# Expert weights split by GpSimd during attention and kept in DRAM, token rows gathered six tiles ahead

### Which function is being tuned?

```python
def _L0_ffn_ref(x, ln1_g, ln1_b, in_proj_w, in_proj_b, out_proj_w, out_proj_b, ln2_g, ln2_b, router_w, router_b, w1, b1, w2, b2):
    ...
    attn = jax.nn.softmax(scores, axis=-1)
    ao = jnp.einsum('bhqk,bkhd->bqhd', attn, v).reshape(B, S, D)
    ao = ao @ out_proj_w.T + out_proj_b
    x = x + ao
    xm = _ln(x, ln2_g, ln2_b).reshape(B * S, D)
    logits = xm @ router_w.T + router_b
    probs = jax.nn.softmax(logits, axis=-1)
    topw, topi = jax.lax.top_k(probs, K)
    topw = topw / jnp.sum(topw, axis=-1, keepdims=True)
    combine = jnp.zeros((T, E), xm.dtype).at[jnp.arange(T)[:, None], topi].add(topw)
    out = jnp.zeros_like(xm)
    for e in range(E):                       # 8 experts, w1 192x768, w2 768x192
        h = jax.nn.gelu(xm @ w1[e] + b1[e], approximate=False)
        y = h @ w2[e] + b2[e]
        out = out + combine[:, e:e + 1] * y
    return x + out.reshape(B, S, D)
```

### What was edited?

Each expert weight matrix is loaded, scaled and split by GpSimd in the block of the first attention (`ExpertHalves`), with loads and stores by SyncE, and the halves are stored in DRAM. In dispatch SyncE loads the halves of all experts into two SBUF tensors, `w1s` and `w2s`, ahead of the stores of the token rows; ScalarE and VectorE no longer split anything there. In the slots the gathered rows have eight buffers instead of four, and GpSimd issues the gather of slot n + 6 before the scatter of slot n. In the second half of a slot's weights the order of the halves is (z f n) instead of (f z n). In `attention` a local name is changed from ROW to KEYS.

```diff
@@ -1751,7 +1751,13 @@
             r = 64 * e + 32
             copy(q2[r:r + 1, 2 * j + gi, b * T:(b + 1) * T], bank[r:r + 1, 0:T]).then_inc(mc[e], 1)
 
+        halves = ExpertHalves(c, ctx) if experts else None
         with nc.Block() as block:
+            @block.sync
+            def _(sp):
+                if experts:
+                    halves.load(sp)
+
             @block.gpsimd
             def _(pool):
                 pool.tensor_copy(idh[:, :], c.const("ident")).then_inc(init, 1)
@@ -1761,7 +1767,10 @@
                 pool.wait_ge(init, 4)
                 for e in range(2):
                     r = slice(64 * e, 64 * e + 64)
-                    pool.tensor_copy(last[r, :, :, e], kT[r, :, ROW:NT:T]).then_inc(init, 1)
+                    pool.tensor_copy(last[r, :, :, e], kT[r, :, KEYS:NT:T]).then_inc(init, 1)
+                if experts:
+                    pool.wait_ge(init, 6)
+                    halves.split(pool)
 
             @block.tensor
             def _(pe):
...
             qkv(c, name + "_qkv", w_qkv, b_qkv, q2, kT, v)
-            attention(c, name, q2, kT, v, aT)
+            attention(c, name, q2, kT, v, aT, experts=name == "att0")
         project(ctx, aT)
...
@@ -2166,17 +2175,89 @@
 def spare_rows(c):
 
     c.token_rows = c.nc.dram_tensor("token_rows", (NT, ROW), F16, kind="Internal").ap()
+    c.w1_halves = c.nc.dram_tensor("expert_w1_halves", (EXPERTS, 2, D, FF), F16, kind="Internal").ap()
+    c.w2_halves = c.nc.dram_tensor("expert_w2_halves", (128, EXPERTS, 2, NF * D), F16, kind="Internal").ap()
+    c.b1_halves = c.nc.dram_tensor("expert_b1_halves", (EXPERTS, 2, FF), F16, kind="Internal").ap()
     c.expert_out = c.nc.dram_tensor("expert_out", (2 * NT + 128, D), F32, kind="Internal").ap()
 
 
-def moe_dispatch(c, blob, cw, eid, goes, comes):
+class ExpertHalves:
+
+
+
+
+    def __init__(self, c, ctx):
+        self.c = c
+        self.w_in = c.sb(ctx, "expert_w_in", [128, 2, FF * D // 128])
+        self.w_halves = c.sb(ctx, "expert_w_halves", [128, 2, 2, FF * D // 128], F16)
+        self.b_in = c.sb(ctx, "expert_b_in", [EXPERTS, FF])
+        self.b_halves = c.sb(ctx, "expert_b_halves", [EXPERTS, 2, FF], F16)
+        self.loaded = [c.sem(f"expert_w_loaded{k}") for k in range(2)]
+        self.stored = [c.sem(f"expert_w_stored{k}") for k in range(2)]
+        self.scaled, self.high, self.low = (c.sem("expert_w_" + q) for q in ("scaled", "high", "low"))
+        self.b_loaded, self.b_stored = c.sem("expert_b_loaded"), c.sem("expert_b_stored")
+        self.matrices = [(w, e) for w in range(2) for e in range(EXPERTS)]
+
+    def load(self, sp):
+        c = self.c
+
+        def store(n):
+            w, e = self.matrices[n]
+            sp.wait_ge(self.low, n + 1)
+            for z in range(2):
+                if w == 0:
+                    dst = c.w1_halves[e, z].rearrange("r n -> (r n)").rearrange("(p n) -> p n", p=128)
+                else:
+                    dst = c.w2_halves[:, e, z, :]
+                sp.dma_start(dst, self.w_halves[:, n % 2, z, :]).then_inc(self.stored[n % 2], 16)
+
+        N = len(self.matrices)
+        for n, (w, e) in enumerate(self.matrices):
+            if n >= 2:
+                sp.wait_ge(self.low, n - 1)
+            if w == 0:
+                src = c.ins["L0_ffn_w1"][e].rearrange("r n -> (r n)").rearrange("(p n) -> p n", p=128)
+                sp.dma_start(self.w_in[:, n % 2, :], src).then_inc(self.loaded[n % 2], 16)
+            else:
+                sp.dma_start(self.w_in[:, n % 2, :].rearrange("p (f n) -> p f n", f=NF),
+                             c.ins["L0_ffn_w2"][e].rearrange("(f p) n -> p f n", p=128)).then_inc(self.loaded[n % 2], 16)
+            if n == 1:
+                sp.dma_start(self.b_in[:, :], c.ins["L0_ffn_b1"]).then_inc(self.b_loaded, 16)
+            if n:
+                store(n - 1)
+        store(N - 1)
+        sp.wait_ge(self.low, N + 1)
+        sp.dma_start(c.b1_halves, self.b_halves[:, :, :]).then_inc(self.b_stored, 16)
+        for k in range(2):
+            sp.wait_ge(self.stored[k], 32 * (N // 2))
+        sp.wait_ge(self.b_stored, 16)
+
+    def split(self, pool):
+        N = len(self.matrices)
+        for n in range(N + 1):
+            if n < N:
+                pool.wait_ge(self.loaded[n % 2], 16 * (n // 2 + 1))
+                if n >= 2:
+                    pool.wait_ge(self.stored[n % 2], 32 * (n // 2))
+                w, high, low = self.w_in[:, n % 2, :], self.w_halves[:, n % 2, 0, :], self.w_halves[:, n % 2, 1, :]
+            else:
+                pool.wait_ge(self.b_loaded, 16)
+                w, high, low = self.b_in[:, :], self.b_halves[:, 0, :], self.b_halves[:, 1, :]
+            pool.tensor_scalar(w, w, W_SCALE, None, ALU.mult).then_inc(self.scaled, 1)
+            pool.wait_ge(self.scaled, n + 1)
+            pool.tensor_copy(high, w).then_inc(self.high, 1)
+            pool.wait_ge(self.high, n + 1)
+            pool.tensor_tensor(low, w, high, ALU.subtract).then_inc(self.low, 1)
+
+
+def moe_dispatch(c, w1s, w2s, cw, eid, goes, comes):
 
 
 
 
     nc = c.nc
     E = EXPERTS
-    W1, W2 = 4 * FF, 2 * NF * D
+    W2 = 2 * NF * D
     with ExitStack() as ctx:
         st = c.sb(ctx, "moen_st", [128, NTILE, 6])
         mv = c.sb(ctx, "moen_mv", [128, NTILE, 2])
...
@@ -2236,46 +2306,39 @@
                 sp.dma_start(row[:, :], c.ins["L0_ffn_router_w"]).then_inc(r_in, 16)
                 sp.dma_start(w[DH:DH + 1, 1, :], c.ins["L0_ffn_router_b"].rearrange("(a n) -> a n", a=1)
                              ).then_inc(r_in, 16)
+                for k, z in ((0, 0), (2, 1)):
+                    sp.dma_start(w1s[:, :, k * FF:(k + 1) * FF], c.w1_halves[:, z, 0:128, :].rearrange("e p n -> p e n")
+                                 ).then_inc(w_in, 16)
+                for k, p, z in ((1, 0, 0), (1, 64, 1), (3, 0, 0)):
+                    sp.dma_start(w1s[p:p + 64, :, k * FF:(k + 1) * FF],
+                                 c.w1_halves[:, z, 128:D, :].rearrange("e p n -> p e n")).then_inc(w_in, 16)
+                sp.dma_start(w2s[:, :, 0:W2], c.w2_halves.rearrange("p e z n -> p e (z n)")).then_inc(w_in, 16)
                 for e in range(E):
-                    s = e % 2
-                    if e == 2:
-                        sp.wait_ge(zero, 3)
-                        view = c.token_rows.rearrange("(i p) d -> p i d", p=TT)
-                        for k in range(G3):
...
-                    if e >= 2:
-                        sp.wait_ge(w_low, 4 * (e - 1))
-                        sp.wait_ge(w_high, 4 * (e - 1))
-                    else:
-                        sp.wait_ge(b_set, 1)
-                    w1 = c.ins["L0_ffn_w1"][e]
-                    sp.dma_start(w1f[:, s, 0, :], w1[0:128, :]).then_inc(w_in[s][0], 16)
-                    for p in (0, 64):
-                        sp.dma_start(w1f[p:p + 64, s, 1, :], w1[128:D, :]).then_inc(w_in[s][0], 16)
-                    sp.dma_start(w2f[:, s, :, :], c.ins["L0_ffn_w2"][e].rearrange("(f p) n -> p f n", p=128)
-                                 ).then_inc(w_in[s][1], 16)
-                    for p in (64, 96):
-                        sp.dma_start(b1f[p:p + 1, s, :], c.ins["L0_ffn_b1"][e:e + 1, :]).then_inc(w_in[s][2], 16)
-                    sp.dma_start(blob[:, e, W1 + W2:].bitcast(F32), c.ins["L0_ffn_b2"][e:e + 1, :].broadcast_to((128, D))
-                                 ).then_inc(b_in, 16)
-                sp.wait_ge(b_in, 16 * E)
+                    sp.dma_start(w2s[:, e, W2:].bitcast(F32), c.ins["L0_ffn_b2"][e:e + 1, :].broadcast_to((128, D))
+                                 ).then_inc(w_in, 16)
+                sp.wait_ge(zeroed, 1)
+                for z, p in enumerate((64, 96)):
+                    sp.dma_start(w1s[p:p + 1, :, 3 * FF:4 * FF],
+                                 c.b1_halves[:, z, :].rearrange("(a e) n -> a e n", a=1)).then_inc(w_in, 16)
+                sp.wait_ge(zero, 3)
+                view = c.token_rows.rearrange("(i p) d -> p i d", p=TT)
+                for k in range(G3):
+                    sp.wait_ge(high, 2 * k + 2)
+                    sp.wait_ge(low, k + 1)
+                    sp.dma_start(view[:, 3 * k:3 * k + 3, :], rows[0:TT, 3 * k:3 * k + 3, :]).then_inc(rows_out, 16)
+                sp.wait_ge(w_in, 16 * (E + 8))
                 sp.wait_ge(rows_out, 16 * G3)
 
             @block.gpsimd
             def _(pool):
-                pool.memset(b1f[64:128, :, :], 0.0).then_inc(b_set, 1)
-                pool.wait_ge(b_set, 1)
                 pool.memset(xT[DH:DH + 1, :, :, :], 1.0).then_inc(ones_row, 1)
                 pool.wait_ge(ones_row, 1)
+                pool.memset(w1s[64:128, :, 3 * FF:4 * FF], 0.0).then_inc(zeroed, 1)
+                pool.wait_ge(zeroed, 1)
                 pool.memset(rows[:, :, 448:ROW], 0.0).then_inc(zero, 1)
                 for n, at in enumerate((448, 480)):
                     pool.wait_ge(zero, n + 1)
```

(109 more changed lines are left out.)

3 lines of the change are left out of this document (removed).

### What does the profiler show before the change?

How to read it: one execution, slowest core, us unless ns; L and a number is a source line. 1 busy time by engine, 2 the same in 40 slices (tenths; PEclk the granted TensorE clock), 3 DMA queues, 4 the chain that set the end, 5 groups by cost and what they waited for, 6 DMA issues and landing times. The chain is left out here.

```text
span 1994.9 us, 35648 instructions
## 1 busy us (share of the span) xinstructions
PE 1500.4 (75%) x13740; PEld 1117.2 (56%) x13740; DVE 1375.3 (69%) x2930; ACT 1074.7 (54%) x1862; POOL 315.6 (16%) x396
## 2 busy tenths in 40 slices
PE   5899993954499849599998504888059599998596
PEld 5888992954366627464445503877047454445274
DVE  6988984798457545649994676776465559993466
ACT  7988992322545326347985425555000438894365
POOL 0000000002567210120000102776000220000100
PEclk9999995876558759698997656999578789997598
DMA  4111001000000010000000333111100000000100
GB/s 128 37 49 33 2 1 44 1 4 1 1 1 1 7 30 1 9 1 1 2 2 5 104 96 110 55 57 52 65 13 0 10 1 2 2 2 4 30 1 32
DMA packets 44499, 49.78 MB, mean 25 GB/s; under 512 B 11000, under 2 KB 37334, under 8 KB 44332
## 3 DMA queue, kind: packets, MB, share of 16 engines
q1 hardware_dynamic: 38354, 32.61, 5.8%
q0 software_dynamic: 3840, 9.18, 1.5%
q10 hardware_dynamic: 2138, 5.72, 1.2%
HBM read 38.32 MB, written 9.19 MB: 24 GB/s over the span
## 5 line engine op out<-in xcount | busy, mean ns | idle before, releaser
L1879 DVE TENSOR_REDUCE att_max<-banks 104x1 f32<-104x512 f32 (+1 forms) x480 | 296.0, 682 | 15.4 <-PE banks L1794 11.3
L1914 ACT ACTIVATE att_p<-banks 104x514 f32<-104x514 f32 (+1 forms) x480 | 261.8, 599 | 35.6 <-PE banks L1837 25.5
L332 PE MATMUL banks<-tok_wT,feature_halves 128*128 128x192 f16 x2592 | 228.0, 248 | 23.4 <-DVE feature_halves L358 12.3
L332 PEld LDWEIGHTS banks<-tok_wT,feature_halves 128*128 128x128 f16 x2592 | 216.0, 99 | 32.4 <-DVE feature_halves L358 18.1
L1853 PE MATMUL banks<-att_p,att_v 104*32 104x257 f32 (+1 forms) x1920 | 163.1, 413 | 0.6
L1837 PE MATMUL banks<-att_q,att_kT 64*104 64x257 f16 (+1 forms) x960 | 156.2, 307 | 2.6 <-ACT att_p L1914 2.5
L1794 PE MATMUL banks<-att_kT,att_q 64*104 64x512 f16 (+1 forms) x480 | 127.7, 428 | 10.1 <-POOL att_last_keys L1764 8.0
L358 DVE TENSOR_TENSOR feature_halves<-features,feature_halves 128x2048 f16<-128x2048 f32 x54 | 123.3, 2284 | 5.5 <-ACT feature_halves L455 5.5
L1837 PEld LDWEIGHTS banks<-att_q,att_kT 64*104 64x104 f16 (+1 forms) x960 | 61.8, 124 | 107.7 <-ACT att_p L1914 80.4
L455 ACT CAST feature_halves<-features 128x2048 f16<-128x2048 f32 x54 | 102.2, 1893 | 9.9 <-PE banks L332 9.1
L2664 DVE COPY expert_w<-expert_weights 128x1536 f32 x80 | 72.3, 907 | 9.3 <-DVE slot_y L2690 7.3
(11 more groups left out here) (462 smaller groups left out, 3525.4 us busy)
## 6 DMA issues: line engine op xcount, KB each, us to landing
tok_w<-in_L_tok_W_dram ACTq DMA_DIRECT2D x4, 1152.0 KB, 7.3
moe_w_in<-in_L_ffn_w_dram SPq DMA_DIRECT2D x8, 576.0 KB, 5.8
expert_y<-expert_out SPq DMA_DIRECT2D x6, 513.0 KB
moe_w_in<-in_L_ffn_w_dram SPq DMA_DIRECT2D x8, 384.0 KB, 3.6
moe_w_in<-in_L_ffn_w_dram SPq DMA_DIRECT2D x16, 192.0 KB, 4.6
raw<-in_x_dram SPq DMA_DIRECT2D x2, 1152.0 KB, 5.3
token_rows<-moe_rows SPq DMA_DIRECT2D x6, 342.0 KB
raw<-in_x_dram SPq DMA_DIRECT2D x2, 896.0 KB, 15.1
```

Of the source, the lines that this page charges most:

```text
L332: ins = pe.matmul(c.bank[t // 2][:, (t % 2) * D:(t % 2 + 1) * D], fh[:, s, q, z, t * 128:(t + 1) * 128], wT[:, y, k, 6 * q + wf, :], start ...
L1879: dve.reduce_max(mx[0:qn, n // NS % 2, 2 * gi + e, k:k + 1], bank_of(unit)[0:qn, 0:ROW], X).then_inc(maxed, 1)
L1914: act.activation(p[0:kn, n % 4, :, :], c.pair[2 + n % 2][0:kn, :].rearrange("p (e q) -> p e q", e=2)[:, :, 0:HALF], ACT.Exp, scale=scale). ...
```

### How long did it take before?

| what | value |
|---|---|
| median of 3 runs | 1972.85 us (1969.68 to 1983.47) |
| profiled execution, its own time | 1996.65 us |
| profiled execution, span of the core | 1994.9 us, mean granted TensorE clock 0.820 |
| busy over the span | TensorE 1500.4 (75%), VectorE 1375.3 (69%), ScalarE 1074.7 (54%), GpSimd 315.6 us (16%) |
| first attention, first to last score product | 890 to 1077 us |
| 900 to 1000 us of it | TensorE 99.18, VectorE 96.64, ScalarE 84.36, GpSimd 0.00 us busy |
| maxima over the scores (line 1879), both attentions | 480, of 682 ns |
| dispatch, from the first load to the last low half | 1107.8 to 1218.2 us |
| slots, from the first gather to the last result | 1219.3 to 1396.4 us |

### What happened to the run time?

Change in run time: -2.7%.

| what | before | after |
|---|---|---|
| median | 1978.16 us (1969.68 to 1989.12, 4 runs) | 1926.26 us (1915.02 to 1930.15, 4 runs) |
| ratio | 1 | 0.9725, 95% interval 0.9657 to 0.9794 |
| profiled execution: own time, span | 1996.65, 1994.9 us | 1927.97, 1926.2 us |
| attention, first GpSimd instruction to the load behind it | 190.5 us | 190.1 us |
| dispatch, first statistics to first gather | 111.5 us | 69.4 us |

The kernel became 2.75% faster, 54 us of 1978 (41 to 68 by the interval).

The account below looks back on a forecast made before the run. The prediction took dispatch's end, late gathers in the slots and GpSimd's work in attention each to have its own limit: 1972.85 - 42 (dispatch) - 15 (slots) + 2 (attention) = 1918 us, range 1899 to 1938.

Parts of the forecast that it names:

- a tail of 45.2 us: End of dispatch, behind the routing result: loading and splitting of the expert weights there would all leave the stage, 45.2 us.
- up to 7 us ahead of the exponential: Dispatch: VectorE waits 8.76 us for the router's exponential while ScalarE splits two experts; about 7 us could go.
- The queue order: Dispatch, SyncE's queue: 11.0 MB of weights delay 2.1 MB of token rows; rows land near 1163, routing ends near 1176.
- Its two terms: Dispatch, SyncE's queue: from about 1109 us at 252 GB/s, the weights take 44 us and the token rows 8.
- The slots: Slots: rows gathered six tiles ahead save 14 us over 40 slots, gathers issued at the start 1 us more.
- What limits a slot: Slots: VectorE's chain and GpSimd's two issues, 1.52 us each, limit a slot to 3.75 to 3.85 us.
- Attention: Attention: GpSimd's splitting takes 110 to 190 us against some 185 us and likely just fits; 2 us allowed.
- The feared way: Attention: splitting slows VectorE's 240 maxima by 40%, 65 us, and outlasts attention by 10; about 1991 us; slower-by-over-1% chance 0.03.

### Why was the prediction right?

The forecast was 1918 us, 55 us less than before (2.8%), in a range of 1899 to 1938. The measured median was 1926.26 us, 2.75% less than the 1978.16 of the kernel before beside it.

**Main cause: the splitting of the expert weights left dispatch.** The forecast gave dispatch 42 us less: a tail of 45.2 us and up to 7 us ahead of the exponential gone, and about 10 us given back because the token rows stand behind 11.0 MB of weights in SyncE's queue. Measured from first statistics to first gather, dispatch fell from 111.5 to 69.4 us, 42.1 us. The tail of 45.2 us went. The router's probabilities came 10.1 us sooner instead of 7, but the new wait for the rows took 13.26 us, so the routing result came 3.2 us later than before, counted from the start of dispatch. The two misses are of nearly one size because the landing of the rows sets the end of routing: what comes sooner ahead of it only makes the wait longer. With the gathers alone put back, so that of the two gains only this one was left, the kernel took 1940.63 us against 1982.50 of the kernel before, 42 us less.

With the loads alone taken from the old kernel its tail still lasted 34.7 us, since VectorE needs 4.35 us for each of 8 experts; faster loads could have given only 10.5 us. More than that needed the arithmetic to leave its place in VectorE's queue behind routing. That GpSimd in attention is the only other place for it is not shown.

**The queue order.** The forecast had the weights delay the token rows, and had both move at the 252 GB/s read from the old tail: 44 us for the 11.0 MB of weights and 8 us for the 2.1 MB of rows, from 1109 us on. Its two terms add up to 1161, though it says 1163, 54 us behind the start. The rows landed 54 us after the weight loads began (1102.15 to 1156.3), yet neither term was right. The weights took 36 us, at 310 GB/s, and the rows 18, at about 118. The two errors cancelled, so the size of this step is luck, while the mechanism, rows that wait behind weights, was right. With the rows stored between the two groups of weights, the wait vanished, dispatch took 56.2 us and the kernel 1915.61 us, 10.7 us less. So this part of the change's possible gain was lost to the order of one queue, not to bandwidth.

**The slots.** The forecast was 15 us from earlier gathers; the slots became 17.3 us shorter (176.7 to 159.4 us), of which 1.2 us came back at the end, where the last scatter waits for the one before. With only the gathers put back, the slots took 174.7 us and the kernel 1940.63 us, 14.4 us more, with TensorE waiting 28 times for rows. So late gathers cost 15.3 us of the slots, and the forecast's 15 us is right in mechanism and size. A slot was forecast at 3.75 to 3.85 us; between the first and the last result it is (1329.5 - 1182.1) / 39 = 3.78 us. What limits a slot was named half right: the chain of VectorE and TensorE does, the time of GpSimd's two issues does not. Two consecutive slots of the kernel after, TensorE's second products and what stands between them:

```profile
1234.21 1.65 PE L2651 MATMUL banks<-expert_w,slot_hidden_halves 128*128 128x192 f16 x18 [0.32 <-DVE slot_hidden_halves L2720]
...
1235.89 0.36 DVE L2727 SCALAR_TENSOR_TENSOR slot_y<-banks,expert_w 128x192 f32<-128x192 f32 x1 [0.48 <-PE banks L2651]
1236.44 1.03 DVE L2701 COPY expert_w<-expert_w2s 128x1344 f32 x1 [0.19 <-DVE slot_y L2727]
...
1237.39 1.01 DVE L2720 TENSOR_TENSOR slot_hidden_halves<-slot_hidden,slot_hidden_halves 128x384 f16<-128x384 f32 x2
1237.65 1.74 POOL L2610 DMA_INDIRECT expert_out<-slot_y,slot_goes  x1 [0.85 <-DMA expert_out<-slot_y,slot_goes]
...
1238.07 1.65 PE L2651 MATMUL banks<-expert_w,slot_hidden_halves 128*128 128x192 f16 x18 [0.32 <-DVE slot_hidden_halves L2720]
```

From product to product 3.86 us: 1.65 us of TensorE, then VectorE's result, weight copy and the first low half, then the next product waits 0.32 us for that low half. GpSimd still waits 0.85 us for its last scatter to land, and no engine waits for its gathers. Its issues have another effect, which the forecast did not have: a gather's issue under way lengthens VectorE's weight copy, and so the slot, by 0.16 us in over half of the slots (the last section shows the rows).

**Attention.** GpSimd's work was put at 110 to 190 us by two rows of other shapes (1.9 to 3.4 ns an element), and attention at 2 us more. It took 110.8 us: 2.7 ns an element for the scaling, 1.0 for the cast and 2.1 for the subtraction, the low end because the cast is far cheaper than any of the rows taken for it. Attention stayed at 190.1 us (190.5 before), so the 2 us allowed for it were not spent. The feared way, GpSimd slowing the 240 maxima by 40%, did not happen: they kept their 682 ns while GpSimd was busy 96.52 of 100 us. The 40% came from no row, and why the maxima stayed free (their input is in PSUM) no run here tests.

**What stays open.** With the splitting alone added to the old kernel, attention was 190.2 us but the whole kernel 0.4% slower (ratio 1.0007 to 1.0074), and no stage of its profile shows the loss. The loss goes with a lower mean granted clock of TensorE (0.821 instead of 0.828 in the median); executions of the old kernel at such a clock take as long. Whether the splitting brings the lower clock is not shown. The sum of the stages is 58.6 us of gain, the medians say 52 to 54.

### What carries over to other kernels?

Preparation of weights that waits behind a serial stage (here routing) can go to an earlier stage whose idle engine can do it, even at the price of a trip through DRAM: what counted here is that it left the queue of the engine that ends the stage, 34.7 of the 45.2 us, and faster loads alone would not have done it. When a long transfer is moved ahead in one queue, look at what stands behind it that somebody waits for sooner; two groups of issues that changed places were worth 10.7 us here. And take the throughput for each kind of transfer by itself: 310 GB/s for the loads and 118 for the stores stood behind an average of 247. A gather issued behind a scatter waits for the result that the scatter waits for: issue it ahead, and give it the buffers (here both were changed together, for 15.3 us).

### What did the runs show of the hardware?

**The clock's rise in the mixer moves from execution to execution.** Windows of TensorE in unchanged code ahead of the change: the kernel before, the kernel after, and the old kernel without the loads of six experts:

```profile
580.00:600.00 20.00, 20.00 (x106) 12.28 (x105) 10.10 (x23) 7.60 (x23) 10.99 (x19) 0.50 0.00 0
600.00:620.00 20.00, 19.92 (x137) 12.88 (x135) 12.62 (x28) 9.97 (x29) 13.93 (x25) 0.70 0.00 1
```

```profile
580.00:600.00 20.00, 19.91 (x137) 12.86 (x136) 12.44 (x26) 8.82 (x25) 13.59 (x25) 0.71 0.00 1
```

```profile
560.00:580.00 20.00, 18.03 (x168) 12.06 (x167) 16.55 (x36) 11.65 (x35) 16.92 (x31) 1.00 0.00 1
```

TensorE sits at the lower level (0.50, 1.2 GHz), busy 40.00 of 40 us from 560 to 600 in the first and 28.00 of 28 from 560 to 588 in the second, and rises to 2.4 GHz near 612 and 592 us. In the third it is busy 22.04 of 29 us from 531 to 560 and rises near 557. The same part of the mixer (first to last masked product on GpSimd) then takes 134.6, 127.2 and 113.5 us. That is 21 us without any change of code in this part, of the size of the whole scatter of the kernel before (1969 to 1993 us) and more than the slots' gain; the lengths of stages in the trace tell apart what medians blur. Why the rise comes at another time is not shown.

**A copy on VectorE and an indirect issue on GpSimd slow each other, by order of start.** In the kernel after, in the slots between 1195 and 1260 us, a gather of 0.97 us began ahead of the weight copy, which then took about 1.02 us:

```profile
1235.83 0.97 POOL L2595 DMA_INDIRECT slot_x<-token_rows,slot_comes  x1 [0.31 <-issue]
...
1236.44 1.03 DVE L2701 COPY expert_w<-expert_w2s 128x1344 f32 x1 [0.19 <-DVE slot_y L2727]
```

Where the copy began first it took 0.86 us, and the gather 1.57:

```profile
1263.47 0.86 DVE L2701 COPY expert_w<-expert_w2s 128x1344 f32 x1 [0.19 <-DVE slot_y L2727]
...
1263.60 1.57 POOL L2595 DMA_INDIRECT slot_x<-token_rows,slot_comes  x1 [0.30 <-issue]
```

In the old order of gathers this copy took 859 ns in the mean. The copy is in the slot's chain, so the slots with the slowed copy last 3.86 us and those with the free one 3.70. The Trainium skill, SBUF — State Buffer, section Who interferes with whom, states that VectorE's two-port copies and GpSimd share a port pair as an exclusive lock and that the order of issue decides who blocks; the trace agrees on who is slowed, with 0.16 us for the copy and 0.6 us for the gather. The copy at 1236.44 started 0.36 us before the gather ended and lost less than half of that.

The same two engines meet in dispatch, where the change moved a zero fill of GpSimd. Before, the fill of 5.21 us ran beside VectorE's step on `moen_sd`, and both ended at about 1116.6:

```profile
1111.34 5.21 POOL L2277 MEMSET expert_weights<- 64x6144 f16 x1
1113.97 2.61 DVE L2371 TENSOR_SCALAR moen_sd<-moen_mv 114x18 f32<-114x18 f32 x1
```

After, the fill was over first, at 1106.37, and the step met only the next one, of 1.06 us, which ended at 1107.49, again with the step:

```profile
1101.15 5.22 POOL L2336 MEMSET expert_w1s<- 64x6144 f16 x1
1106.43 1.06 POOL L2338 MEMSET moe_rows<- 128x1152 f16 x1
1106.80 0.72 DVE L2417 TENSOR_SCALAR moen_sd<-moen_mv 114x18 f32<-114x18 f32 x1
```

The step is 1.9 us shorter, which fits one engine waiting for the other; no run moved the fill alone.
